# V, energies and attention moves of a fused attention block re-tiled, with a new order of work

### What is the reference?

```python
# x: (1024, 64, 14, 64) f32 = batch, channel, sequence, embedding
n = group_norm(x)                      # 32 groups over the last axis, 2 values each with all of H, W
q = n @ Wq.T + bq;  k = n @ Wk.T + bk;  v = n @ Wv.T + bv
energy  = einsum('bcqd,bckd->bcqk', q, k)            # 14 x 14 for each channel
energy1 = einsum('al,bclv->bcav', w_c, energy)
energy1 = layer_norm(energy1) * ln_g + ln_b
att = softmax(energy1 / 8)
out = x + einsum('bcal,bclv->bcav', att, v)
```

### What was edited?

V is computed in 64 by 64 tiles, 32 matmuls a pair in place of 16. The energies are computed one sample at a time, in tiles of 64 rows by 28 columns with 28 moving columns, 64 matmuls a pair in place of 32; H is stored densely and by one ScalarE instruction in place of two. x is padded in groups of 28 to 32 in place of 56 to 64, with the same total size. The attention of a unit is moved by four DMAs of 32 partitions in place of eight of 28. The square of the group means is added on VectorE, which leaves one matmul in place of two for the group means; part of the layer norm's reciprocal root moves from GpSimd to VectorE. The result of a pair is one VectorE instruction in place of two. All engines walk through units, in a new order: on TensorE the two samples' energies stand apart, with other work between them, and V comes six pairs and the outputs eight pairs behind.

```diff
-V_SLOTS = 8
-W_SLOTS = 4
+V_SLOTS = 4
+W_SLOTS = 12
...
-O_LAG = 7
-STATS_LEAD = 5
...
-        hbd = sb("hbd", [P, 2, 2 * GROUPS, SETS, QUAD])
+        hs = sb("hs", [P, 2, SIDES, BLOCKS, 2, ROWS])
...
-        def data_columns(q, j):
-            return columns(q, j * COLS // 2, COLS // 2).rearrange("p (g w) -> p g w", w=FOUR)[:, :, 0:DATA]
+        def data_columns(q, r):
+            return columns(q, r * COLS // 2, COLS // 2).rearrange("p (g w) -> p g w", w=QUAD)[:, :, 0:ROWS]
...
+        def block_at(r, i, jj=0):
+            return ((r * BLOCKS + i) * 2 + jj) * QUAD
+
+        UNITS = range(-2, NU + 7)
...
-                for c in range(2):
-                    for b in range(SETS):
-                        for j in range(2):
-                            rows, to = FOUR * c + QUAD * b, FOUR * c + ROWS * j
-                            sp.dma_start(att_bd[to:to + ROWS, k, b, j].rearrange("p u i w -> p (u i w)"),
-                                         att_t[rows:rows + ROWS, u % 2, j].rearrange("p u i w -> p (u i w)")
-                                         ).then_inc(att_moved[k], DMA)
+                for j in range(4):
+                    rows = slice(QUAD * j, QUAD * j + QUAD)
+                    sp.dma_start(att_bd[rows, k, j % 2].rearrange("p n w -> p (n w)"),
+                                 att_t[rows, u % 2].rearrange("p n w -> p (n w)")).then_inc(att_moved[k], DMA)
...
-                after(act, e_mm, q - 1)
-                for b in range(SETS):
-                    nc.scalar.activation(
-                        hbd[batch(b), q % 2, :, b, 0:ROWS].rearrange("p (y h) w -> p y h w", y=SIDES),
-                        ps_h[batch(b), :, 0:HALF].rearrange("p y (h w) -> p y h w", w=ROWS),
-                        ACT.Identity, bias=h_bias[batch(b), k:k + 1],
-                        scale=gscale[batch(b), k:k + 1]).then_inc(hbd_ready, 1)
+                after(act, e_mm, SETS * (q - 1))
+                nc.scalar.activation(hs[:, q % 2].rearrange("p y i h w -> p y (i h w)"), ps_h[:, :, 0:HALF],
+                                     ACT.Identity, bias=h_bias[:, k:k + 1],
+                                     scale=gscale[:, k:k + 1]).then_inc(hs_ready, 1)
...
-            def squared_mean(q):
-                act.wait_ge(aggr_ready, q + 1)
-                after(act, gm_mm, groups(q - 2 * GN_PAIRS))
-                m, n = q // GN_PAIRS % 2, q % GN_PAIRS
-                nc.scalar.activation(mean_sq[:, m, n:n + 1], moments[:, m, n, 0:1],
-                                     ACT.Square).then_inc(mean_sq_ready, 1)
...
+            def second_moment(q):
+                m, n = q // GN_PAIRS % 2, q % GN_PAIRS
+                dve.wait_ge(aggr_ready, q + 1)
+                nc.vector.scalar_tensor_tensor(
+                    out=moments[:, m, n, 1:2], in0=moments[:, m, n, 0:1], scalar=moments[:, m, n, 0:1],
+                    in1=moments[:, m, n, 1:2], op0=ALU.mult, op1=ALU.add).then_inc(second_ready, 1)
...
+            def rsqrt_squares(u):
+                dve.wait_ge(lrs0_ready, u + 1)
+                nc.vector.tensor_tensor(lsq[:], lrs0[:], lrs0[:], ALU.mult).then_inc(lsq_ready, 1)
+
+            def rsqrt_residues(u):
+                dve.wait_ge(lsq_ready, u + 1)
+                nc.vector.scalar_tensor_tensor(out=lve[:], in0=lvar[:], scalar=LN_EPS, in1=lsq[:], op0=ALU.add,
+                                               op1=ALU.mult).then_inc(lve_ready, 1)
+
+            def row_scales(u):
+                dve.wait_ge(lve_ready, u + 1)
+                after(dve, t1_ready, u)
+                nc.vector.scalar_tensor_tensor(out=lrs[:], in0=lve[:], scalar=-3.0, in1=lrs0[:], op0=ALU.add,
+                                               op1=ALU.mult).then_inc(lrs_ready, 1)
...
             def v_rows(q):
                 pe.wait_ge(wts_ready, q + 1)
-                pe.wait_ge(xt_loaded[q % X_SLOTS], fills(q))
                 after(pe, vs_ready, q)
                 for i in range(BLOCKS):
                     for b in range(SETS):
-                        v = nc.tensor.matmul(ps_v[0:V_ROWS, b, i * EMB:(i + 1) * EMB],
-                                             columns(q, 2 * i * FOUR, V_ROWS)[batch(b)],
-                                             wts[batch(b), q % W_SLOTS, P:P + EMB], start=True, stop=True)
-                        if i == BLOCKS - 1:
-                            v.then_inc(v_mm, 1)
+                        for r in range(SIDES):
+                            v = nc.tensor.matmul(ps_v[HALF_ROWS * r:HALF_ROWS * r + HALF_ROWS, b,
+                                                      i * EMB:(i + 1) * EMB],
+                                                 columns(q, block_at(r, i), HALF_ROWS)[batch(b)],
+                                                 wts[batch(b), q % W_SLOTS, P:P + EMB], start=True, stop=True)
+                v.then_inc(v_mm, 1)
...
+                    for r in range(SIDES):
                         for b in range(SETS):
-                            rows = slice(FOUR * c, FOUR * c + DATA)
-                            o = nc.tensor.matmul(ps_o[batch(b), c, i * DATA:(i + 1) * DATA],
+                            rows = slice(HALF_ROWS * r, HALF_ROWS * r + TALL)
+                            o = nc.tensor.matmul(ps_o[batch(b), r, i * DATA:(i + 1) * DATA],
                                                  vs[rows, q % V_SLOTS, b, i],
-                                                 att_bd[rows, u % BD_SLOTS, b, :, q % UNIT, i, 0:ROWS],
+                                                 att_bd[rows, u % BD_SLOTS, :, (q % UNIT * SETS + b) * BLOCKS + i,
+                                                        0:ROWS],
                                                  start=True, stop=True)
...
-                pe.wait_ge(mean_sq_ready, q + GN_PAIRS)
+                pe.wait_ge(second_ready, q + GN_PAIRS)
                 after(pe, gvar_ready, groups(q - GN_PAIRS))
                 after(pe, o_bias_ready, groups(q - GN_PAIRS))
                 after(pe, cent_ready, q // UNIT - 2)
-                nc.tensor.matmul(group_moments, part["group"], moments[:, m], start=True, stop=False)
-                nc.tensor.matmul(group_moments[:, :, 1], part["group"], mean_sq[:, m],
-                                 start=False, stop=True).then_inc(gm_mm, 1)
+                nc.tensor.matmul(group_moments, part["group"], moments[:, m], start=True,
+                                 stop=True).then_inc(gm_mm, 1)
...
-            def energies(q):
-                pe.wait_ge(hbd_ready, SETS * (q + 1))
-                after(pe, en_ready, q)
-                for j in range(2):
-                    for i in range(BLOCKS):
+            def energies(q, b):
+                if b == 0:
+                    pe.wait_ge(hs_ready, q + 1)
+                    after(pe, en_ready, q)
+                else:
+                    pe.wait_ge(e_mm, SETS * q + 1)
+                for i in range(BLOCKS):
+                    for r in range(SIDES):
                         for c in range(2):
-                            g, m = 2 * i + c, BLOCKS * j + i
-                            e = nc.tensor.matmul(ps_e[FOUR * c:FOUR * c + TALL, m * WIDE:(m + 1) * WIDE],
-                                                 hbd[:, q % 2, 2 * g + j].rearrange("p b w -> p (b w)")[:, 0:TALL],
-                                                 columns(q, g * FOUR + j * ROWS, WIDE), start=True, stop=True)
+                            at = QUAD * (2 * r + c)
+                            e = nc.tensor.matmul(ps_e[at:at + ROWS, (b * BLOCKS + i) * ROWS:(b * BLOCKS + i + 1) * ROWS],
+                                                 hs[batch(b), q % 2, r, i, c],
+                                                 columns(q, block_at(r, i, c), ROWS)[batch(b)],
+                                                 start=True, stop=True)
                 e.then_inc(e_mm, 1)
 
-            for q in STEPS:
-                u = q // UNIT - 1
-                if has(q):
-                    v_rows(q)
-                if has(q - O_LAG):
-                    outputs(q - O_LAG)
-                if q % UNIT == 1 and has(q + 3):
-                    group_means(q + 3)
-                if q % UNIT == 0 and has(q + 2):
-                    bias_products(q + 2)
-                if q % UNIT == 0 and unit(u):
-                    mixing(u)
-                if has(q + 1):
-                    h_columns(q + 1)
-                if has(q):
-                    energies(q)
+            for u in UNITS:
+                if has(2 * u - 2):
+                    energies(2 * u - 2, 1)
+                if has(2 * u):
+                    h_columns(2 * u)
+                if has(2 * u + 2):
+                    group_means(2 * u + 2)
+                if has(2 * u - 1):
+                    energies(2 * u - 1, 0)
+                if has(2 * u - 6):
+                    v_rows(2 * u - 6)
+                if has(2 * u - 8):
+                    outputs(2 * u - 8)
```

(182 more changed lines are left out.)

178 lines of the change are left out of this document (59 added, 119 removed).

### Where does the old version spend its time?

One profiled execution on the slowest core, in us unless ns is written; L12 is line 12 of the kernel. 1 busy time (PEld: TensorE's weight loads), 2 busy tenths in 40 slices (PEclk: granted clock), 3 DMA queues, 4 the chain that ended last, 5 costly groups with the idle time before them and its releaser, 6 DMA issues.

```text
span 552.9 us, 25306 instructions; the slowest of 8 cores (543.4 to 552.9 us)
## 1 busy us (share of the span) xinstructions
PE 507.1 (92%) x10888; PEld 402.7 (73%) x10888; DVE 316.7 (57%) x711; ACT 322.2 (58%) x545; POOL 270.9 (49%) x428
## 2 busy tenths in 40 slices
PE   1899997999999999999999999999999999999422
PEld 1677776778877788777877788877887778877322
DVE  7334474555666655665566566665567666455541
ACT  1567765566666676666766667666666667664100
POOL 3315644554545555544544555554454555554510
PEclk9999998899999999999999999999999999999655
DMA  7920154355653555544555455544554432222333
GB/s 230 334 76 2 36 149 136 124 152 157 178 173 121 171 167 170 167 142 146 178 177 157 130 170 176 165 150 147 161 179 148 162 113 96 92 95 99 101 113 121
DMA packets 29438, 79.63 MB, mean 144 GB/s; under 512 B 5648, under 2 KB 5648, under 8 KB 29328
## 3 DMA queue, kind: packets, MB, share of 16 engines
q1 hardware_dynamic: 29184, 77.62, 44.7%
q10 hardware_dynamic: 144, 0.41, 0.3%
HBM read 33.96 MB, written 29.36 MB: 115 GB/s over the span
## 4 chain that ended last, share of the span: by engine, by line
PE 89%; issue 2%; SPq 2%; DVE 1%; POOL 1%; DMA 1%; DVEq 0%; POOLq 0%
PE ps_e L675 21%; PE ps_v L612 21%; PE ps_h L664 18%; PE ps_o L627 13%; PE ps_m L654 10%; SPq L247 2%; PE ps_m L646 2%; PE ps_m L639 2%; PE ps_m L647 1%; PE ps_m L640 1%; DVE res L535 1%; DMA att_bd<-att_t 1%; POOL att L312 1%; POOL cg L304 0%; DVE esum L495 0%
## 5 line engine op out<-in xcount | busy, mean ns | idle before, releaser
L372 ACT ACTIVATE hbd<-ps_h,h_bias,gscale 64x896 f32<-64x896 f32 x128 | 139.6, 1091 | 60.5 <-PE ps_h L664 58.8
L535 DVE SCALAR_TENSOR_TENSOR res<-ps_o,o_bias,xt 128x448 f32<-128x448 f32 x128 | 81.5, 678 | 149.8 <-PE ps_o L627 149.8
L675 PEld LDWEIGHTS ps_e<-xt,hbd 128*60 128x60 f32 x4096 | 117.8, 135 | 41.1 <-issue 41.1
L675 PE MATMUL ps_e<-xt,hbd 128*60 128x32 f32 x4096 | 124.9, 220 | 0.0
L612 PE MATMUL ps_v<-wts,xt 64*120 64x64 f32 x2048 | 121.7, 269 | 0.0
L612 PEld LDWEIGHTS ps_v<-wts,xt 64*120 64x120 f32 x2048 | 112.9, 182 | 3.9 <-issue 1.3
L304 POOL TENSOR_TENSOR cg<-cent,g_all 128x448 f32<-128x448 f32 x32 | 36.5, 1142 | 159.4 <-DVE cent L501 159.4
L664 PE MATMUL ps_h<-xt,wts 128*128 128x448 f32 x256 | 111.3, 558 | 0.0
L627 PE MATMUL ps_o<-att_bd,vs 56*64 56x56 f32 x4096 | 80.8, 231 | 27.7 <-DMA att_bd<-att_t 12.4
L627 PEld LDWEIGHTS ps_o<-att_bd,vs 56*64 56x64 f32 x4096 | 71.9, 144 | 33.5 <-DMA att_bd<-att_t 17.3
L381 ACT ACTIVATE vs<-ps_v 120x1024 f32<-120x1024 f32 x64 | 65.6, 1024 | 24.0 <-PE ps_v L612 24.0
(11 more groups left out here) (57 smaller groups left out, 441.4 us busy)
## 6 DMA issues: line engine op xcount, KB each, us to landing
xt<-in_x_t SPq DMA_DIRECT2D x64, 512.0 KB, 5.0
out_t<-res SPq DMA_DIRECT2D x64, 448.0 KB, 2.9
att_bd<-att_t SPq DMA_DIRECT2D x256, 56.0 KB
const<-in_consts ACTq DMA_DIRECT2D x1, 399.0 KB, 7.0
```

The lines of the kernel that those rows point to most:

```text
L372: nc.scalar.activation(hbd[batch(b), q % 2, :, b, 0:ROWS].rearrange("p (y h) w -> p y h w", y=SIDES), ps_h[batch(b), :, 0:HALF].rearrange( ...
L535: nc.vector.scalar_tensor_tensor(out=res[:, q % RES_SLOTS].rearrange("p (i c w) -> p i c w", c=2, w=DATA)[:, :, c], in0=ps_o[:, c, 0:HALF] ...
L675: e = nc.tensor.matmul(ps_e[FOUR * c:FOUR * c + TALL, m * WIDE:(m + 1) * WIDE], hbd[:, q % 2, 2 * g + j].rearrange("p b w -> p (b w)")[:, ...
```

### How fast was the old version?

| | before |
|---|---|
| median of three runs, us | 557.7 |
| span of the profiled execution, us | 552.9 |
| TensorE matmuls busy | 507.1 us (92%), 10888 records |
| TensorE weight loads busy | 402.7 us (73%) |
| VectorE busy | 316.7 us (57%) |
| ScalarE busy | 322.2 us (58%) |
| GpSimd busy | 270.9 us (49%) |
| DMA traffic | 79.63 MB, mean 144 GB/s |
| chain that ended last | TensorE 89% of the span |
| of it, by tile | energies 21%, V 21%, H 18%, outputs 13%, mixing 10% |

### What happened to the run time?

Change in run time: +16.5%.

The changed kernel takes 649.52 us (median of four, 647.79 to 650.41) where the kernel before takes 558.18 us beside it; the ratio is 1.1645 with a 95% interval of 1.1592 to 1.1699. It is 91 us slower; 520 us was forecast.

What follows compares the result with a forecast made beforehand. TensorE was taken as the bound, 15.38 us a unit over 32 units. V saving 1.3 us, group means 0.22, energies costing about 0.35 made net about 1.2 us a unit, 38 us in all: 520 us, range 480 to 570.

Steps and rivals of the forecast that it cites:

- That TensorE bounds the kernel: Steady part: TensorE's matmuls fill every microsecond, 15.38 us a unit, 492 us over 32 units; other compute engines have room.
- V at 17 to 19 ns a record, 0.65 us saved a pair: V in 64 by 64 tiles: 64 records, 1.08 to 1.24 us a pair against 1.83, saving 1.3 us a unit.
- The energies, forecast 0.35 us a unit dearer: Energies as 128 smaller records a pair: 0.56 us a unit more at 17 ns each, taken as about 0.35.
- The way to the other side: Energy tiles sharing 64 rows do not overlap: 1.3 us a unit more, 600 us; slower by over 0.5% had 0.22.
- The rate of 17 ns a record: Outputs, tiles of nearly 64 by 64: 64 records in 1.08 us; rate used for V and first for energies.
- The clock: TensorE's granted clock, taken as full in the steady part and half at the pipeline's end.

### Why was the prediction wrong?

**The main cause.** TensorE ran out of instructions. The change makes two records out of one in V and in the energies, 16968 matmul records in place of 10888 and as many weight loads, and packs them into runs of 512 instructions that take under 4 us at full speed. Instructions come in packets of 16 KB, 256 at a time, and 73 of TensorE's 83 gaps of over 0.6 us stand at the same place modulo 256, in the middle of groups where the program has no wait. The stops at these block boundaries sum to 127.1 us of the 647.9 us span; in the kernel before they are 3.4 us. Two runs turned the cause on and off: with V alone put back on tiles of 128 columns, 4096 instructions fewer, the changed kernel took 594 to 609 us in place of 649.5, although V itself became slower; and with V alone put on 64 by 64 tiles in the kernel before, it took 580.2 us in place of 559.4, although V itself became 44.5 us shorter.

**That TensorE bounds the kernel** was right, and it stayed the engine to look at: no other engine or data transfer stands in its waits with more than 7.4 us. The step that failed is the one built on it: that TensorE's matmuls would go on filling every microsecond, so that the sum of their times gives the end. Time between them was put at nothing. The sum did fall, from 507.1 to 491.5 us of busy time. The engine's idle time grew by 110.6 us, from 45.8 to 156.4, and 110.6 - 15.6 is the 95.0 us by which the span grew.

**V at 17 to 19 ns a record, 0.65 us saved a pair**, was right: 64 records in 1.09 us, 17 ns each, 0.74 us saved a pair. In the kernel before with nothing else changed, V's busy time went from 121.7 to 77.2 us.

**The energies, forecast 0.35 us a unit dearer,** were mis-sized to the safe side. A sample's 64 records take 0.67 us, 10.5 ns each, so a pair costs 1.34 us against 1.88 and a unit 1.1 us less. The way to the other side that was named, tiles on the same 64 rows that do not overlap at 25.7 ns each, did not happen; its 600 us lay on the right side for a reason that is not there. The Trainium skill's page TensorEngine Tiling (Array Packing), Key Properties, says that tiles operate independently; 10.5 ns a record against 25.7 agrees.

**The rate of 17 ns a record** was read from the outputs of the kernel before, 64 records in a row, 128 instructions, with H or another long matmul in front of the next run. It says what the array can do and not what the instruction supply can keep up: a block of 256 instructions at that rate takes about 2.2 us. In the changed kernel without data traffic, the fetch of the next block starts 1.14 us after a block that ends in a stop began (median), takes 1.03 us, and TensorE goes on 1.38 us after its end: about 3.6 us a block. In the kernel before a block took 5.96 us (median) and 2 of 85 ended in a stop, so that little of this could be seen in its times, though its 86 instruction packets stood in the table of queues.

**Data traffic** has no term in the prediction. But the fetch came later where data moved: in the changed kernel's trace, of the blocks that ended in a stop, those with fewer than 20 data packets between their start and the fetch of the next saw it start after 1.11 us (median), those with more than 150 after 3.26 us. This count exaggerates, since a longer wait holds more packets by itself. Sorted by how busy the DMA engines were in the first 0.8 us of a block, the fetch started after 1.14 us (median of 60 blocks, under 5% busy) and after 1.77 us (55 blocks, over half busy). Taking the steady loads, stores and attention moves away brought the changed kernel from 649.5 to 593.5 us, and the kernel before only from 557.7 to 542.2. That the fetch waits in line behind the data fits all of this, but no view shows the line itself.

**The clock** was taken as full. After a stop of 1.33 us and, 3.5 us later, one of 3.24 us, the granted clock was 0.57 and then 0.50 (1.2 of 2.4 GHz), and the H that followed took 3.28 us where another took 1.70. Over the whole profile H, the same 256 records, is busy for 154.3 us against 111.3. Where the clock was full through a whole H, it was busy for 1.77 us (median) in the changed kernel and 1.75 us before, so nearly all of these 43 us are the clock's doing, on H alone, and they hide how much the new tiles saved. The small tiles by themselves do not set the clock: with the same tiles, the changed kernel had a mean granted clock of 0.842 (156.4 us idle) and, without data traffic, 0.897 (127.0 us idle); with the halves of H and of the mixing put between the groups of small tiles it had 0.870 (125.9 us idle) and, without data traffic, 0.943 (97.7 us idle).

The Trainium skill's page Runtime: NRT & Kernel Launch, section Instruction fetch mechanics, says that instructions are refilled in blocks of 16 KiB, 256 of them, and the packets and the place of the gaps agree; it also calls the cost of crossing a block "mostly hidden", and there the trace decides otherwise for this kernel: 127.1 us against 3.4 us before.

What stays open: how the 91 us would divide between the stops and the clock, which no run parted, since the 15.6 us less of busy time hold both the faster tiles and the slower clock. An estimate of what the tiles are worth with all instructions at hand comes from the full-clock pieces of the chain: four samples' energies at 0.67, two of V at 1.09, of the outputs at 0.93 and of H at 1.70, one mixing at 1.61 and about 0.7 of small products make 12.4 us a unit against 15.38. No kernel here reached it. Putting the halves of H and of the mixing between the groups of small tiles did not test the packing cleanly: issue fell from 127.8 to about 77 us, but the kernel took 654 to 665 us, since this order brought a wait of 23.0 us for ScalarE's copy of V and dearer long matmuls.

### What carries over to other kernels?

Before cutting matmuls into smaller tiles, divide the time of the densest run by its instructions, weight loads included. Here a block of 256 TensorE instructions that ended in a stop lasted about 3.6 us without data traffic, and 5.6 us (median) where more than 150 data packets ran before the fetch. From the 3.6 us comes an estimate for this kernel: with 128 loads and 128 matmuls in a block, a cut below some 28 ns for a load and its matmul together, averaged over a block, gains nothing more. "Issue" in the chain (time in which the engine waited for nothing that the profile shows), in the middle of a group without a wait and at even distances of instructions, is the sign of starving; the queue table's instruction packets give the size of the block. And a stop can cost twice: look at the granted clock behind it, on matmuls that did not change.

### What did the runs show of the hardware that was not expected?

Instruction fetches of TensorE came later where the kernel's own data moved, as if both shared a line: with over 150 data packets in between, a fetch that takes 1 us started 3.26 us after the start of the block before it (median of the stops), and 1.11 us after it with fewer than 20. From the end of a fetch to the first instruction of its block there were 1.24 to 1.47 us in eight of ten stops of the changed kernel, with traffic or without.

A sample's energies, tiles of 64 rows by 28 columns, ran at 10.5 ns a record, a load and a matmul each, for 50 to 64 records in a row; tiles of 128 rows by 60 columns, in the kernel before, took 29 ns. Long matmuls parted by groups of small tiles cost more than together: at full clock two halves of H took 1.02 us each where a whole one took 1.77. The Trainium skill's page TensorEngine Tiling (Array Packing), Key Properties, says that changing the tiling mode drains TensorE, which would fit; no run here parted it from other causes.
